# Preparing the second attention inside the first mixture, rotations over three engines, and both mixtures' routing in smaller pieces

### What is the reference?

```python
x = x + attn0(norm(x))   # 16 heads of 8, softmax(q k^T / sqrt(128)) v, plus a second layer norm of its input
x = x + moe0(norm(x))    # 8 experts of 64, sigmoid scores, top 2, weights over their sum; gelu; a shared expert of 64
x = x + attn1(norm(x))   # 8 query heads, 4 kv heads of 128, rotary embedding, causal softmax, output projection
x = x + moe1(norm(x))    # own RMS norm and scale, 16 experts of 128, top 4 by softmax, clipped swiglu, adds its input again
def moe0(x):
    scores = sigmoid(x @ gate_W) * route_scale
    top, idx = top_k(scores, 2); w = top / top.sum(-1)
    h = gelu(einsum('bsd,edh->bseh', x, W1) + b1)
    return sum_e gate_e * (h_e @ W2_e + b2_e) + gelu(x @ Ws1 + bs1) @ Ws2 + bs2
def attn1(x):
    q, k, v = x @ Wq, x @ Wk, x @ Wv
    q = q * cos + rotate_half(q) * sin; k = k * cos + rotate_half(k) * sin
    return softmax(causal(q k^T / sqrt(128))) v @ Wo
```

### Which lines change?

The core of the diff, in two parts. First the helpers and the first mixture: the inverse root has three steps, batch 0 is marked and weighed in the block of the first attention, the gate is scored in two halves, the first mixture's order of work is another, and it now holds the second attention's preparation of batch 0 (a new class keeps its buffers).

```diff
@@ -118,7 +118,7 @@
     chain.after(dve.tensor_scalar(work.bitcast(I32), value.bitcast(I32), 1, None, ALU.logical_shift_right))
     chain.after(dve.tensor_scalar(out.bitcast(I32), work.bitcast(I32), -1.0, GUESS, ALU.mult, ALU.add))
     chain.after(dve.tensor_scalar(value, value, -0.5, None, ALU.mult))
-    for _ in range(4):
+    for _ in range(3):
         chain.after(dve.tensor_tensor(work, out, out, ALU.mult))
         chain.after(dve.tensor_tensor(work, work, value, ALU.mult))
...
+            last = dve.bn_stats(self.moments.raw[:, tile, :], x[:, tile, :])
+        chain.after(last)
+
+    def aggregate(self, dve, chain, b):
+        of = slice(b * TB, (b + 1) * TB)
+        for tile in range(b * TB, (b + 1) * TB):
+            last = dve.bn_aggr(self.moments.both[:, tile, :], self.moments.raw[:, tile, :])
+        chain.after(last)
+        chain.after(dve.tensor_scalar(self.moments.of_root[:, of], self.moments.variance[:, of], 1e-5, None, ALU.add))
+
+    def find_inverse(self, dve, chain, b):
+        of = slice(b * TB, (b + 1) * TB)
+        inverse_root(dve, chain, self.moments.inverse[:, of], self.moments.of_root[:, of], self.moments.root[:, of])
+
+    def normalise(self, engine, x, tile):
+        return engine.tensor_scalar(self.normed[:, tile, :], x[:, tile, :], self.moments.both[:, tile, 0:1],
+                                    self.moments.inverse[:, tile:tile + 1], ALU.subtract, ALU.mult)
+
+    def raise_in(self, act, bank, c):
+        return act.activation(self.inT[0][:, c * CH:(c + 1) * CH], bank, ACT.Copy)
+
+    def lower_in(self, dve, bank, c):
+        cols = slice(c * CH, (c + 1) * CH)
...
@@ -741,6 +802,8 @@
                     dve.wait_ge(mix_in, 16 * 14)
                     dve.wait_ge(mix_scored, 1)
                     m0.rank(dve, chain, 0)
+                    m0.mark(dve, chain, 0)
+                    chain.after(m0.weigh(dve, chain, 0))
 
                 def take_ring(use):
...
@@ -830,11 +893,11 @@
                         e = 2 * step + x
                         act.wait_ge(score_ready, e + 1)
                         act.activation(probs[:, step % PROBS, x, :], score_bank[e % SCORES][:, :], ACT.Exp, scale=SCALE0).then_inc(prob_ready, 1)
+                        if e == LAST_AHEAD:
+                            act.wait_ge(mix_gate, 2)
+                            m0.score(act, max_bank[SPARE][:, 0, :], 0).then_inc(mix_scored, 1)
                     if k == 1 and u >= 1:
                         take(u - 1)
-                    if u == UNITS0 - 1 and k == 6:
-                        act.wait_ge(mix_gate, 1)
-                        m0.score(act, max_bank[SPARE][:, 0, :], 0).then_inc(mix_scored, 1)
                 take(UNITS0 - 1)
 
...
@@ -968,9 +1032,11 @@
                     next_place()
                     use(u, 1)
                     if u == UNITS0 - 1:
-                        score_experts()
+                        score_experts(0)
                     next_place()
                     next_scores(2)
+                    if u == UNITS0 - 1:
+                        score_experts(1)
                     next_place()
                     next_scores(1)
...
@@ -1087,36 +1160,62 @@
                     wait_from(dve, sum_ready, c)
                     dve.tensor_tensor(weighed[:, m, :], hidden[:, m, :], wgt_bank[m % 2][:, :], ALU.mult).then_inc(weighed_ready, 1)
 
-                m0.mark(dve, chain, 0)
-                m0.weigh(dve, chain, 0).then_inc(parts_ready, 1)
                 chain.after(add_heads(dve, t, 1, H0 - 2, H0))
                 take_parts(0)
                 chain.after(m0.find_moments(dve, chain, t.x, 1))
+                m0.find_inverse(dve, chain, 1)
                 weigh_hidden(0, 0)
+                m0.normalise(dve, t.normed0, t.x, FIRST).then_inc(normed_ready, 1)
+                weigh_hidden(0, 1)
+                m0.normalise(dve, t.normed0, t.x, FIRST + 1).then_inc(normed_ready, 1)
+                weigh_hidden(0, 2)
                 take_parts(1)
-                m0.find_inverse(dve, chain, 1)
-                weigh_hidden(0, 1)
-                m0.normalise(dve, t.normed0, t.x, FIRST).then_inc(normed_ready, 1)
-                weigh_hidden(0, 2)
-                m0.normalise(dve, t.normed0, t.x, FIRST + 1).then_inc(normed_ready, 1)
                 weigh_hidden(0, 3)
-                weigh_hidden(1, 0)
                 dve.wait_ge(prob_ready, 1)
                 m0.rank(dve, chain, 1)
+                weigh_hidden(1, 0)
+                m0.mark(dve, chain, 1)
                 weigh_hidden(1, 1)
-                m0.mark(dve, chain, 1)
+                m0.weigh(dve, chain, 1).then_inc(parts_ready, 1)
                 weigh_hidden(1, 2)
-                m0.weigh(dve, chain, 1).then_inc(parts_ready, 1)
+                take_parts(2)
                 weigh_hidden(1, 3)
                 add(0)
-                take_parts(2)
                 take_parts(3)
                 for c in range(2, NCH):
                     for m in range(NP0):
                         weigh_hidden(c, m)
-                        if m == NP0 - 1:
+                        if m == 1:
                             add(c - 1)
+                        if c == 2 and m == 1:
+                            dve.wait_ge(added, 2)
+                            a1.take_stats(dve, chain, t.x, 0)
+                        if c == 2 and m == 2:
+                            a1.aggregate(dve, chain, 0)
+                        if c == 2 and m == 3:
+                            a1.find_inverse(dve, chain, 0)
+                            dve.sem_inc(next_root, 1)
+                for c in range(FIRST):
+                    dve.wait_ge(next_high, c + 1)
+                    a1.lower_in(dve, hid_bank[c][:, :], c).then_inc(next_low, 1)
                 add(NCH - 1)
+
+            @block.gpsimd
+            def _(pool):
+                for c in range(NCH):
+                    cols = slice(c * CH, (c + 1) * CH)
+                    pool.wait_ge(partT_out, c + 1)
+                    pool.tensor_copy(weightT32[:, cols], weightT[:, cols]).then_inc(part32_ready, 1)
+                    if c == 1:
+                        pool.tensor_copy(a1.mask16[:, :], t.mask32[:, :])
+                        pool.tensor_copy(a1.identity16[:, :], t.identity[:, :])
+                        pool.wait_ge(next_w_in, 48)
+                        a1.raise_weights(pool).then_inc(next_w_high, 1)
+                        pool.wait_ge(next_w_high, 1)
+                        a1.lower_weights(pool)
+                pool.wait_ge(next_root, 1)
+                for tile in range(TB):
+                    a1.normalise(pool, t.x, tile).then_inc(next_normed, 1)
...
@@ -1142,18 +1241,25 @@
                     activate(0, j)
                 for j in range(NU):
                     activate(1, j)
+                    if j == 1:
+                        take_turned(FIRST)
                     if j == 2:
-                        take_turned(FIRST)
-                    if j == 3:
                         take_turned(FIRST + 1)
-                act.wait_ge(gate_ready, 1)
-                m0.score(act, spare, 1).then_inc(prob_ready, 1)
                 for c in range(1, NCH):
                     leave(c - 1)
+                    if c == 1:
+                        act.wait_ge(gate_ready, 2)
+                        m0.score(act, spare, 1).then_inc(prob_ready, 1)
                     if c + 1 < NCH:
                         for j in range(NU):
                             activate(c + 1, j)
+                for c in range(FIRST):
+                    act.wait_ge(next_turned, c + 1)
+                    a1.raise_in(act, hid_bank[c][:, :], c).then_inc(next_high, 1)
                 leave(NCH - 1)
+                for c in range(FIRST):
+                    act.wait_ge(next_low, c + 1)
+                    a1.keep_whole(act, hid_bank[c][:, :], c)
 
             @block.tensor
...
@@ -1198,6 +1303,7 @@
                     wait_from(pe, out_ready, c)
                     pe.wait_ge(act_ready, c * NU + 1)
                     pe.matmul(sum_bank[:, :], m0.ws2[:, :], hidden[:, NP0, :], start=True, stop=False).then_inc(shared_used, 1)
+                    pe.wait_ge(part32_ready, c + 1)
                     pe.matmul(sum_bank[:, :], m0.b2x3[:, :], weightT32[:, c * CH:(c + 1) * CH], start=False, stop=False)
                     for m in range(NP0):
                         pe.wait_ge(weighed_ready, c * NP0 + (m + 1))
@@ -1209,20 +1315,26 @@
                         if c + 1 < NCH:
                             up(c + 1, m + 1)
                         if c == 0 and m == 0:
+                            turn_in(FIRST)
+                        if c == 0 and m == 1:
                             turn_parts(1)
-                        if c == 0 and m == 1:
-                            turn_in(FIRST)
+                            turn_in(FIRST + 1)
                         if c == 0 and m == 2:
-                            turn_in(FIRST + 1)
```

(200 more changed lines are left out.)

151 lines of the change are left out of this document (82 added, 69 removed).

### What does the profiler show before the change?

The page is one execution under the profiler, slowest core; times in us unless marked ns, Lnnn a source line. Parts: engine busy times, 40 slices in busy tenths (PEclk is TensorE's granted clock), DMA queues, the critical chain, the costliest instruction groups (busy, mean ns, idle before and its releaser), DMA issues. The chain is left out here.

```text
span 1042.8 us, 16193 instructions
## 1 busy us (share of the span) xinstructions
PE 939.0 (90%) x5608; PEld 538.2 (52%) x5608; DVE 728.0 (70%) x1498; ACT 624.1 (60%) x1245; POOL 345.9 (33%) x385
## 2 busy tenths in 40 slices
PE   3699999999999998895799999999999999889898
PEld 2222323222232323333567676777777676678797
DVE  6889999999999984537345454545454547676776
ACT  3268888888888884322455555555565554355665
POOL 5700000000000000004594847575666653245322
PEclk9689999999999998897799999999999999999999
DMA  3400111110000000000000000000000020000000
GB/s 67 154 27 22 37 54 36 42 32 24 22 20 21 1 2 1 0 1 17 1 11 1 1 6 11 1 2 6 11 1 1 6 82 1 0 2 11 11 12 11
DMA packets 23370, 20.03 MB, mean 19 GB/s; under 512 B 5176, under 2 KB 17440, under 8 KB 23288
## 3 DMA queue, kind: packets, MB, share of 16 engines
q1 hardware_dynamic: 23288, 18.99, 6.2%
HBM read 14.26 MB, written 4.59 MB: 18 GB/s over the span
## 5 line engine op out<-in xcount | busy, mean ns | idle before, releaser
L832 ACT ACTIVATE probs<-score_bank 128x512 f32<-128x512 f32 x512 | 267.9, 601 | 75.3 <-PE score_bank L908 75.1
L698 DVE TENSOR_REDUCE halves<-max_bank 128x2 f32<-128x1024 f32 x256 | 298.4, 1218 | 11.0 <-PE max_bank L868 8.9
L1457 ACT ACTIVATE a_probs<-a_scores,a_lowest 128x896 f32<-128x896 f32 (+7 forms) x128 | 94.9, 742 | 117.5 <-DVE a_lowest L1452 117.0
L1807 PE MATMUL a_sum<-a_turned,a_v 128*128 128x512 f32 (+3 forms) x384 | 158.9, 501 | 1.4 <-ACT a_headsT L1718 1.3
L868 PE MATMUL max_bank<-k_stack,q_stack 48*128 48x512 bf16 x512 | 117.3, 397 | 24.9 <-DVE halves L698 24.7
L921 PE MATMUL summed<-probs,v_tile 128*32 128x512 f32 x1024 | 138.8, 615 | 0.0
L908 PE MATMUL score_bank<-q_stack,k_stack 50*128 50x512 bf16 x512 | 132.6, 386 | 3.7 <-ACT probs L832 2.2
L1452 DVE TENSOR_REDUCE a_lowest<-a_scores 128x1 f32<-128x896 f32 (+7 forms) x128 | 96.1, 755 | 42.1 <-PE a_scores L1446 42.1
L625 POOL COPY v_tile<-values 128x128 f32<-128x128 f32 x16 | 4.6, 294 | 303.3 <-PE summed L921 303.2
L1798 PE MATMUL a_turn<-identity,a_probs 128*128 128x128 f32 x576 | 95.7, 275 | 5.9 <-ACT a_probs L1457 5.4
L1654 DVE COPY a_turned<-a_turn 128x512 f32<-128x512 f32 x96 | 57.4, 598 | 53.5 <-PE a_turn L1798 53.2
(11 more groups left out here) (282 smaller groups left out, 1630.5 us busy)
## 6 DMA issues: line engine op xcount, KB each, us to landing
rope<-in_rope SPq DMA_DIRECT2D x8, 256.0 KB, 3.0
rope<-in_L_ffn_mlp_w SPq DMA_DIRECT2D x8, 256.0 KB, 4.5
q_parts<-l_q_parts SPq DMA_DIRECT2D x2, 768.0 KB, 4.7
k_parts<-l_k_parts SPq DMA_DIRECT2D x2, 768.0 KB, 6.1
q_stack<-q_parts SPq DMA_DIRECT2D x30, 48.0 KB
k_stack<-k_parts SPq DMA_DIRECT2D x30, 48.0 KB
x<-in_L_attn_x SPq DMA_DIRECT2D x2, 512.0 KB, 4.2
q_stack<-shift SPq DMA_DIRECT2D x64, 2.0 KB
```

Of the source, the lines that this page charges most:

```text
L698: dve.reduce_max(halves[:, u % 2, half, :].rearrange("p (x t) -> p x t", x=2)[:, :, qt], max_bank[place % RING][:, :, :], AX_X).then_inc(f ...
L832: act.activation(probs[:, step % PROBS, x, :], score_bank[e % SCORES][:, :], ACT.Exp, scale=SCALE0).then_inc(prob_ready, 1)
L1457: act.activation(probs[:, k % 2, c, 0:row_width(n)], scores[n % 2][:, 0:row_width(n)], ACT.Exp, bias=lowest[:, n % 8:n % 8 + 1], accum_out ...
L1807: pe.matmul(sum_bank[:, skipped(k, j):CH], v[:, BLOCKS[k][0], j, :], turned[:, m % SLOTS, skipped(k, j):CH], start=(j == 0), stop=(TURNED_ ...
```

### How fast was the old version?

| | us |
|---|---|
| median of the timed runs | 1046.99 |
| profiled execution | 1044.53 |
| its span | 1042.8 |
| PE busy | 939.0 (90%) |
| DVE busy | 728.0 (70%) |
| ACT busy | 624.1 (60%) |
| POOL busy | 345.9 (33%) |

### Did it help?

Faster: a run takes 2.3% less time than it did.

The changed kernel takes 1024.05 us, the median of 4 runs (1022.33 to 1026.34), against 1047.69 us (1046.92 to 1049.65) of the kernel before beside it: a ratio of 0.9773 with a 95% interval of 0.9747 to 0.9799. Its profiled execution has a span of 1020.4 us, against 1042.8. TensorE (PE) works through the same 5608 matmuls: its idle time fell by 12.9 us and its busy time by 9.5 (939.0 to 929.5 us), while VectorE's went from 728.0 to 734.2 and GpSimd's from 345.9 to 357.9. The mean granted clock rose from 0.961 to 0.968. Worked out from these means, and if TensorE was busy throughout the slow stretches, that is about 8 us of the gain (an estimate). How much of it the change brings about was not separated.

A forecast was written before the change was run, and what follows sets the result against it. The prediction took hand-overs between engines, not TensorE's rate, as the bound where the change acts. Terms 5.5 + 8 + 1.5 + 4 = 19 us off 1047.0, rounded down by 1, gave 1029 us, range 1021 to 1037.

The forecast's parts named there:

- the opening of the first mixture: First mixture's start: marking batch 0 ahead of the stage, turning weights first and reordering VectorE was to save 5.5 us.
- the 1 set aside for chunk 2: First mixture, chunk 2: 1 us taken off the forecast gain for new work between that chunk's products.
- the rotations: Second attention's opening: two GpSimd operations per rotation instead of three were to bring scores forward by about 1.5 us more.
- the second mixture: First two chunks: smaller VectorE pieces, normalising on GpSimd and a clamp one step earlier were to return about 4 us.
- The joint between the first mixture and the second attention: Last addition to first projection: preparing batch 0 earlier was to remove about 10 us, less 2 for a queued copy: 8.
- the 4.56 us wait: First mixture, chunk 0: the second product waits 4.56 us for VectorE, busy with moments and roots; to be removed entirely.
- the late start: First mixture's start: weights are transposed only at 409.05 because VectorE first marks and weighs batch 0; about 1 us recoverable.
- batch 1's preparation gives some of a larger gain back: Second attention's opening: preparing batch 1 was to offset part of a larger gain, leaving about 1.5 us; no separate size given.
- The rival of 1051 us: First mixture, attention opening and 68 clamp steps: stalls and clamp delays (20 us) end at about 1051 us; slower 0.03.

### Why the prediction held, and which of its steps did not

The forecast was 1029 us, range 1021 to 1037, faster at 0.95; the kernel took 1024.05. The direction and the range held, but the sum is right in one of its terms alone. By the traces the span fell by 22.4 us, where 18 were forecast. Two terms were too large: the opening of the first mixture brought 3.0 us in place of 4.5 (5.5 less the 1 set aside for chunk 2), and the rotations lost 2.0 us where 1.5 were to be gained. Two were too small: the second mixture brought 7.5 us in place of 4, and the attention's loop 5.9 in place of nothing. That the misses of 5.0 us one way and 9.4 the other leave only 4.4 is luck.

**The joint between the first mixture and the second attention: right, and the largest single cause.** It brought 8.0 of the 22.4 us. The forecast took about 10 us off the way from the last addition to the first projection and put 2 us back for the last copy of the sum that queues behind two copies of the transposes, 8 us net. Measured were 9.66 us off (11.58 to 1.92) and 1.63 us more for the chunk ahead of it, 8.0 net. With the preparation moved behind the last addition, and still for batch 0 alone, that way took 12.20 us. The first projection then came 8.0 us later from the mixture's first product (74.09 us instead of 66.08), and the span grew from 1020.4 to 1027.2 us. So the gain comes from doing statistics, root, rows, transposes and splits behind the mixture's products.

**The opening of the first mixture: right in itself, wrong in what was left of it.** The step "I take back the 4.56 us wait and about 1 us of the late start: 5.5 us" counted a gain at chunk 0 as one that lasts. The late start was not taken back: the stretch up to the first spreading of weights became 0.28 us longer, as TensorE's first products took double time (granted clock 0.50 from 404 to 408 us, 1.00 in the kernel before). Chunk 0 became 6.57 us shorter, but chunk 1 grew by 2.06 and chunk 2 by 1.21 us. The forecast did not read the new order in chunk 1, in which VectorE waits 6.74 us for scores and then ranks before it weighs. With the old order of that chunk put back, chunk 1 took 13.25 us instead of 17.40; 2.87 us of that were lost again in chunk 3, in a stretch at a granted clock of 0.58, and the kernel took 1021.24 us. The 1 us that was set aside for work between the products of chunk 2 was about right: with the preparation moved behind the last addition that chunk took 12.04 us again, in place of 13.25.

**The rotations and first scores: right in size, wrong in the net.** GpSimd was to have two operations for each rotation instead of three, and the scores were to come 1.5 us earlier. They came 1.60 us earlier from the first projection: 1.2 with the third rotation (12.36 us instead of 13.54), the rest because the last two projections no longer stand in front of them. But "batch 1's preparation gives some of a larger gain back" was no sum: from the first score matmul to the loop the kernel lost 3.59 us (15.40 to 18.99), with TensorE idle 6.19 us for the last rotation's swap and 1.88 us for batch 1's rows. The two projections that were moved behind the first scores are part of that stretch as well. These two steps together cost 2 us where 1.5 us of gain were counted.

**The attention's loop: missed altogether.** The forecast had nothing for it, though the diff lets VectorE and ScalarE reuse a buffer once a rotation is summed, where they had waited for its lowering. That change also holds in the loop. In the profile before, VectorE waited there 7 times and 12.6 us in total for GpSimd; afterwards never. With the old condition put back in the loop alone the waits returned (13.2 us, 7 times) and the loop took 401.66 us instead of 397.67, 3.99 of the 5.86 us that it had gained. Most of the rest, 1.58 us, is one stretch of 4 us at a granted clock of 0.57 that the changed kernel runs at 1.00.

**The second mixture: right mechanism, undersized.** The term was 4 us over the first two chunks, about half of the 8.2 us by which chunk 1 was longer than one without routing. Chunk 0, 10.4 us longer (37.01 against 26.66), was not read. The two chunks gave back 4.14 and 3.40 us; over the whole mixture it was 7.48 us (128.75 to 121.27), as chunk 2 grew by 1.19 and the last one shrank by 1.13. With the old steps and the rows on VectorE put back alone the mixture took 6.97 us more, with the late clamp put back alone 4.16 more. But 2.40 of the 6.97 us are a stretch at a granted clock of 0.60 that the kernel before, with the same steps, ran at 1.00. So both parts are worth 4 to 5 us while the other is in place, and less without it. The forecast treated the clamp as a help for the routed chunks only, but it takes about 1.1 us off a chunk without any routing too (26.48 to 25.35 us).

**The rival of 1051 us did not occur as a whole.** Two of its three parts came, in small: the inserted statistics and roots cost 1.2 us in chunk 2 of the first mixture, and batch 1's preparation is part of 3.59 us lost in the opening of the attention. The third, that a clamp which waits for a fresh activation costs 0.3 us in each of 68 steps, did not. VectorE does wait for activations more often (24 times, 8.9 us, against 2 times, 4.9 us), but with the clamp two steps ahead this no longer reaches TensorE: its down products show no idle time in front of them, against 4.2 us before.

### What carries over to other kernels?

At a joint between two stages, count what the first instruction of the bottleneck engine needs, and start that in the stage ahead as soon as its inputs are final; with half the tiles prepared, but behind the last addition, the way to the first projection still took 12.20 us, against 1.92 with the same work in the stage ahead. When a diff relaxes a condition in a shared helper, look up every caller, above all those in a loop: a wait of 1.8 us in the mean that looks local came seven times. Follow a saving in an early chunk through the chunks behind it: work that waits for a late input belongs behind whatever the bottleneck engine needs first. And before a difference between two traces is put down to an edit, compare the granted clock of the stretch: here four such differences held 1.6 to 2.9 us that lay in stretches which one of the two kernels alone ran at a granted clock near 0.6, and the other at 1.00.

### What did the hardware show beyond that?

Plain row operations of VectorE from SBUF to SBUF, 128x128 in f32, took 0.34 to 0.35 us each while GpSimd was idle (16 of them in 4.19 us before the change). Among the rotations of the second attention's opening four of eight took 0.33 to 0.37 us, and the four beside a product or a sum of GpSimd 1.29 to 1.42 us:

```profile
L287 POOL TENSOR_SCALAR normed<-x,a_token_both,a_token_inverse x8: 791/794/800, 456.6 to 462.1; 128x128 f32<-128x128 f32 x8
L287 DVE TENSOR_SCALAR normed<-x,a_token_both,a_token_inverse x8: 333/828/1421, 492.5 to 499.1; 128x128 f32<-128x128 f32 x8
```

The lines give minimum, median and maximum of one operation in ns, GpSimd's own rows in the mixture first. In the timeline the row that started at 494.25 lasted until 495.67, and GpSimd's sum from 494.32 to 495.58. Each of the four slow rows ended 0.08 to 0.09 us behind such an operation of GpSimd. VectorE's products out of PSUM beside GpSimd's sums kept their 0.69 us. The Trainium skill, "SBUF — State Buffer", section "Who interferes with whom", says that VectorE and GpSimd share a pair of ports under an exclusive lock and that a `tensor_scalar` can take it in a two-port mode; the ends that lie 0.08 to 0.09 us apart agree with that. The 8 rows cost 6.3 us in place of 2.1. The last rotation's product on VectorE stood behind four of them, its swap behind that, and TensorE's 6.19 us of idle time ended with the swap, so they are part of the 3.59 us lost in that opening; how much of it was not separated.

The other surprise is TensorE's clock: in the kernel before the granted clock fell to 0.57 in a window (897 to 901 us) before which TensorE had been busy without a gap for 4 us with 16-column matmuls, and it did not fall in the like stretch of the changed kernel. Why is open.
